# Windowed attention with late projections inside its steps and its probabilities in halves

**Profile.** How to read it: one execution, slowest core, us unless ns; L and a number is a source line. 1 busy time by engine, 2 the same in 40 slices (tenths; PEclk the granted TensorE clock), 3 DMA queues, 4 the chain that set the end, 5 groups by cost and what they waited for, 6 DMA issues and landing times.

```text
span 294.5 us, 7305 instructions; the slowest of 8 cores (285.7 to 294.5 us)
## 1 busy us (share of the span) xinstructions
PE 264.0 (90%) x2847; PEld 229.3 (78%) x2847; DVE 177.7 (60%) x456; ACT 119.4 (41%) x310; POOL 88.7 (30%) x169
## 2 busy tenths in 40 slices
PE   8979695889999799999999777997898999999992
PEld 3546564779899699999999445776688999999992
DVE  4418436726877364786556689578457655765552
ACT  3277430314333242423445726775542334333330
POOL 1287815107312110411225275364332005000000
PEclk9999976569999799999999897799999999999998
DMA  7897600005000000000002002000000000000001
GB/s 185 231 317 233 187 36 2 4 2 172 0 2 1 0 2 0 2 0 3 0 3 51 21 0 56 0 3 3 2 0 2 0 2 0 19 21 1 2 0 36
DMA packets 8017, 11.80 MB, mean 40 GB/s; under 512 B 1165, under 2 KB 3886, under 8 KB 7984
## 3 DMA queue, kind: packets, MB, share of 16 engines
q1 hardware_dynamic: 7260, 11.22, 13.3%
q10 hardware_dynamic: 724, 0.13, 0.2%
HBM read 9.90 MB, written 0.52 MB: 35 GB/s over the span
## 4 chain that ended last, share of the span: by engine, by line
PE 69%; DVE 13%; issue 5%; DMA 4%; ACT 3%; POOL 3%; SPq 0%; DVEq 0%; POOLq 0%; ACTq 0%
PE f_gate_ps L914 15%; PE f_out_ps L914 15%; PE f_up_ps L914 15%; DMA aa_stage<-in_pieces 4%; PE aa_qkv_ps L769 4%; PE f_misc_ps L1332 2%; PE at_yT_ps L1790 2%; PE aa_s_ps L784 2%; PE at_pT_ps L1767 2%; PE aa_att_ps L797 1%; ACT at_probsT L1603 1%; DVE f_up_ps L1093 1%; DVE keep_x L1077 1%; PE aa_att_ps L806 1%; DVE at_neg_max L1661 1%
## 5 line engine op out<-in xcount | busy, mean ns | idle before, releaser
L1019 ACT CAST f_mid_hi<-f_up_ps 128x256 fp32r<-128x256 f32 (+1 forms) x64 | 25.2, 393 | 67.9 <-DVE f_up_ps L1093 67.9
L1093 DVE TENSOR_TENSOR f_up_ps<-f_up_ps,f_silu 128x256 f32<-128x256 f32 (+1 forms) x64 | 29.2, 456 | 32.0 <-PE f_up_ps L914 30.5
L914 PE MATMUL f_out_ps<-keep_w_hi,f_mid_hi 128*128 128x256 f32 x144 | 41.4, 287 | 2.5 <-DVE f_mid_lo L1108 2.0
L1108 DVE TENSOR_TENSOR f_mid_lo<-f_up_ps,f_mid_hi 128x256 fp32r<-128x256 f32 (+1 forms) x64 | 28.7, 448 | 24.5 <-ACT f_mid_hi L1019 24.4
L1014 ACT ACTIVATE f_silu<-f_gate_ps 128x256 f32<-128x256 f32 (+1 forms) x64 | 25.9, 404 | 40.6 <-PE f_gate_ps L914 40.4
L421 POOL TENSOR_TENSOR keep_w_lo<-aa_stage,keep_w_hi 128x512 fp32r<-128x512 f32 x24 | 30.0, 1276 | 38.6 <-ACT keep_w_hi L416 38.6
L914 PE MATMUL f_out_ps<-keep_w_lo,f_mid_hi 128*128 128x256 f32 x144 | 40.7, 282 | 0.0
L914 PE MATMUL f_out_ps<-keep_w_hi,f_mid_lo 128*128 128x256 f32 x144 | 40.4, 280 | 0.0
L1077 DVE SCALAR_TENSOR_TENSOR keep_x<-f_out_ps,keep_w_fin,keep_x 128x256 f32<-128x256 f32 x72 | 33.6, 476 | 2.4 <-issue 1.8
L914 PEld LDWEIGHTS f_out_ps<-keep_w_hi,f_mid_hi 128*128 128x128 f32 x144 | 27.0, 188 | 4.2 <-DVE f_mid_lo L1108 3.9
L914 PEld LDWEIGHTS f_out_ps<-keep_w_hi,f_mid_lo 128*128 128x128 f32 x144 | 27.1, 188 | 0.0
(11 more groups left out here) (216 smaller groups left out, 623.3 us busy)
## 6 DMA issues: line engine op xcount, KB each, us to landing
aa_stage<-in_pieces SPq DMA_DIRECT2D x8, 768.0 KB, 10.0
aa_wa<-in_wa SPq DMA_DIRECT2D x1, 768.0 KB, 8.2
out<-keep_x SPq DMA_DIRECT2D x4, 128.0 KB, 1.8
keep_x<-in_x SPq DMA_DIRECT2D x1, 384.0 KB, 4.1
aa_lowA<-in_lowA SPq DMA_DIRECT2D x1, 384.0 KB, 17.3
aa_lowB<-in_lowB SPq DMA_DIRECT2D x1, 384.0 KB, 15.3
ab_w<-in_wb SPq DMA_DIRECT2D x1, 384.0 KB, 3.6
at_vw<-ab_v SPq DMA_DIRECT2D x4, 96.0 KB, 2.7
```

What stands on the lines that cost most here:

```text
L914: ins = pe.matmul(out_ap, a, b, start=(n == 1), stop=(n == 3 * len(pairs)))
L1019: act.copy(mid_hi[s % MIDS][:, cols], up_ps[k][:, cols]).then_inc(hi_done, 1)
L1093: dve.tensor_tensor(up_ps[k][:, cols], up_ps[k][:, cols], silu[k][:, cols], ALU.mult).then_inc(mid_done, 1)
L1108: dve.tensor_tensor(mid_lo[s % MIDS][:, cols], up_ps[k][:, cols], mid_hi[s % MIDS][:, cols].bitcast(F32), ALU.subtract).then_inc(lo_done, 1)
```

**Old kernel.**

| | us |
|---|---|
| time, median of 2 runs | 298.32 (298.23 to 298.4) |
| the profiled execution's own time | 296.31 |
| its span on the slowest core | 294.5 |
| PE busy | 264.0 (90%) |
| DVE busy | 177.7 (60%) |
| ACT busy | 119.4 (41%) |
| POOL busy | 88.7 (30%) |

**Task.**

```python
x = x + attn_a(layernorm(x)); x = x + ffn(layernorm(x))
x = x + attn_b(layernorm(x))        # the stage changed
x = x + ffn(layernorm(x))           # router weights first
...
# attn_b, per window chunk
q = rope(x @ Wq + bq); k, v = split(x @ Wkv + bkv); k = rope(k)
scores = q_c @ k_c.T * scale        # k_c: 16 meta keys and the window
scores = where(allowed, scores, -inf)
y = softmax(scores) @ v_c
return y @ Wo + bo
```

**Patch.** The late projections of tiles 3 and 4 are moved: scores of unit 1 come ahead of the projection of `late_a`; the projection of `late_b`, the cosine and sine products, the rotations and the key transposes move into steps 0 to 3. Exponentials, sums, reciprocals, normalization, transposes and copies of a unit's probabilities are done in two parts, one for each key head, each with its own semaphore count; `r_sum` gets two buffers. An output projection is one piece, its residual in the same step. The router's statistics, normalization and transposes move into the last three steps; its logits and the first expert pair come ahead of the last weighing, and the last output and its residual go into the first steps of the mixture. In the first mixture a wait is split over two steps.

```diff
 # experts: vector, tensor
+                if n < 2:
+                    before["dve_rest"][n](dve)
...
+                if n == 1:
+                    before["pe_rest"](pe)
...
-                    if pieces and s == 4 + late:
-                        pe.wait_ge(pieces.low_added, MERGED)
+                    if pieces and s in (4 + late, 5 + late):
+                        pe.wait_ge(pieces.low_added, MERGED - 1 + s - (4 + late))
...
 # attend_b: gpsimd
         def normalize(u):
             s = u % RING
-            pool.wait_ge(r_ready, u + 1)
-            pool.tensor_tensor(probs[s][:], probs[s][:], r_sum[:].unsqueeze(2).to_broadcast([P, N, KEYS]),
-                               ALU.mult).then_inc(p_ready, 1)
+            for m in range(M):
+                part = blocks(m)
+                pool.wait_ge(r_ready, u * M + m + 1)
+                pool.tensor_tensor(probs[s][:, part, :], probs[s][:, part, :],
+                                   r_sum[u % 2][:, part].unsqueeze(2).to_broadcast([P, CHUNKS, KEYS]), ALU.mult).then_inc(p_ready, 1)
         def step(i, j):
             u = i * U + j
-            if u == 0:
-                split_lo(pool, U, 0, 2 * U)
-                proj.pool_lo(late_b)
+            if u < 2:
+                proj.pool_sin((late_a, late_b)[u])
             if has(u, 1):
                 normalize(u + 1)
-            if u >= 1 and has(u, 4):
+            if has(u, 4):
                 split_lo(pool, i + 2, j, u + 4)
+            if u < 2:
+                proj.pool_lo((late_a, late_b)[u])
+            if u == NU - 3:
+                router.pool_scale()
...
 # attend_b: scalar (save_pT and exps in a loop over m as well)
         def step(i, j):
             u = i * U + j
             if has(u, 3):
                 save_qT(u + 3, 1 - j)
-            if u == 0:
-                proj.act_kT(late_a)
-                split_hi(act, U, 0, 2 * U)
-                exps(U)
-                proj.act_hi(late_b)
-            if u >= 1 and u + 2 == NU - 1:
+            if has(u, 2):
                 exps(u + 2)
             save_pT(u, j)
+            if u < 2:
+                proj.act_hi((late_a, late_b)[u])
+            if has(u, 4):
+                split_hi(act, i + 2, j, u + 4)
             if u == 1:
+                proj.act_kT(late_a)
+            if u == 3:
                 proj.act_kT(late_b)
-            if u >= 1 and has(u, 4):
-                split_hi(act, i + 2, j, u + 4)
             if u >= 1 and has(u, 3):
-                exps(u + 2)
-            if has(u, 4):
-                window(act, i + 2, j, u + 4)
+                window(act, *divmod(u + 3, U), u + 3)
+            if u == NU - 3:
+                act.activation(keep["warmed"][:], keep["idle"][:, 0:1], ACT.Silu)
+            if u == NU - 2:
+                router.act_hi(0)
...
 # attend_b: vector (sum_up in a loop over m as well)
         def step(i, j):
             u = i * U + j
             if j == 1 and i >= 1:
                 save_yT(i - 1)
-            if j == 1 and i >= 2:
-                residual(i - 2)
+            if u == 0:
+                proj.dve_cos(late_a)
             if has(u, 2):
                 find_max(u + 2)
                 subtract(u + 2)
-            if u == 0:
-                proj.dve_rotate(late_b)
+            if u == 1:
+                proj.dve_cos(late_b)
             if has(u, 1):
                 sum_up(u + 1)
+            if u < 2:
+                proj.dve_rotate((late_a, late_b)[u])
+            if u == NU - 2:
+                router.dve_normalize()
+            if u == NU - 1:
+                router.dve_lo(0)
+            if j == 1 and i >= 1:
+                residual(i - 1)
+            if u == NU - 3:
+                dve.wait_ge(x_added, router.n)
+                router.dve_statistics()
...
-        proj.dve_cos(late_a)
-        sum_up(0)
         find_max(1)
         subtract(1)
-        proj.dve_cos(late_b)
-        proj.dve_rotate(late_a)
+        sum_up(0)
         run(step)
-        dve.wait_ge(x_added, router.n)
-        router.dve_statistics()
-        router.dve_normalize()
-        residual(OWN_TILES - 2)
-        save_yT(OWN_TILES - 1)
-        router.dve_lo(0)
-        residual(OWN_TILES - 1)
...
 # attend_b: tensor (transpose_p in a loop over m as well)
             if u >= 1:
                 weigh_values(u - 1)
+            if j == 1 and i >= 1:
+                output(i - 1)
             if u == 1:
+                proj.pe_transpose_k(late_a)
+            if u == 3:
                 proj.pe_transpose_k(late_b)
-            if j == 0 and i >= 2:
-                output(i - 2, 1)
-            if j == 1 and i >= 1:
-                output(i - 1, 0)
             if has(u, 3):
                 transpose_q(pe, u + 3)
+            if u == 1:
+                proj.pe_project(late_b)
             if has(u, 1):
                 transpose_p(u)
-            if u == 0:
-                proj.pe_transpose_k(late_a)
+            if u == NU - 2:
+                pe.wait_ge(proj.kT_saved, TILES)
+                router.pe_transposes(0)
...
+        scores(1, 1, True)
         proj.pe_project(late_a)
-        scores(1, 1, True)
-        proj.pe_project(late_b)
         run(step)
-        weigh_values(NU - 1)
-        output(OWN_TILES - 2, 1)
-        pe.wait_ge(proj.kT_saved, TILES)
-        router.pe_transposes(0)
-        output(OWN_TILES - 1, 0)
-        output(OWN_TILES - 1, 1)
         router.pe_logits()
         first_pair(pe)
         router.pe_logits_back()
+        weigh_values(NU - 1)
```

More of the change, by code:

```diff
@@ L1441, in attend_b @@
     sums = t.sb("sums", [P, N])
-    r_sum = t.sb("r_sum", [P, N])
+    r_sum = [t.sb(f"r_sum{s}", [P, N]) for s in range(2)]
     yT = t.sb("yT", [P, RH, CHUNKS, CHUNK])
@@ L1474, in run, with blocks @@
                 step(i, j)
+    def blocks(m):
+        return slice(m * CHUNKS, (m + 1) * CHUNKS)
     def split_lo(pool, i, j, u):
@@ L1536, in head_pe, with save_yT, residual, output @@
         transpose_q(pe, s)
+    def save_yT(i):
+        dve = nc.vector
+        dve.wait_ge(o_ready, i * U + U)
+        if i >= 1:
+            dve.wait_ge(wo_ready, i)
+        dve.tensor_copy(yT[:].rearrange("p r c t -> p c r t"),
+                        yT_ps[:, 0:YW].rearrange("p (c r t) -> p c r t", r=RH, t=CHUNK)).then_inc(yT_saved, 1)
+    def residual(i):
+        dve = nc.vector
+        dve.wait_ge(wo_ready, i + 1)
+        dve.tensor_tensor(x_sb[:, FIRST_OWN + i, :], x_sb[:, FIRST_OWN + i, :], wo_ps[:, 0:D], ALU.add).then_inc(x_added, 1)
+    def output(i):
+        pe = nc.tensor
+        if i == 0:
+            pe.wait_ge(proj.qkv_saved, TILES)
+        else:
+            pe.wait_ge(x_added, i)
+        pe.matmul(wo_ps[:, 0:D], proj.ones[:], proj.bo[:], start=True, stop=False)
+        pe.wait_ge(yT_saved, i + 1)
+        for half in range(2):
+            ins = pe.matmul(wo_ps[:, 0:D], yT[:, half].rearrange("p c t -> p (c t)"), proj.wo[:, half, :],
+                            start=False, stop=(half == 1))
+        ins.then_inc(wo_ready, 1)
+    def last_residual(dve):
+        residual(OWN_TILES - 1)
+        dve.wait_ge(x_added, OWN_TILES)
     def sync(sp):
@@ L1565, in normalize @@
             s = u % RING
-            pool.wait_ge(r_ready, u + 1)
-            pool.tensor_tensor(probs[s][:], probs[s][:], r_sum[:].unsqueeze(2).to_broadcast([P, N, KEYS]),
-                               ALU.mult).then_inc(p_ready, 1)
+            for m in range(M):
[3 more added lines that the diff above has]
+                                   r_sum[u % 2][:, part].unsqueeze(2).to_broadcast([P, CHUNKS, KEYS]), ALU.mult).then_inc(p_ready, 1)
         def step(i, j):
             u = i * U + j
-            if u == 0:
-                split_lo(pool, U, 0, 2 * U)
-                proj.pool_lo(late_b)
+            if u < 2:
+                proj.pool_sin((late_a, late_b)[u])
             if has(u, 1):
                 normalize(u + 1)
-            if u >= 1 and has(u, 4):
+            if has(u, 4):
                 split_lo(pool, i + 2, j, u + 4)
-        proj.pool_sin(late_a)
+            if u < 2:
+                proj.pool_lo((late_a, late_b)[u])
+            if u == NU - 3:
+                router.pool_scale()
+        split_lo(pool, 1, 1, 3)
         normalize(0)
-        split_lo(pool, 1, 1, 3)
-        proj.pool_sin(late_b)
-        proj.pool_lo(late_a)
         run(step)
-        router.pool_scale()
     def scalar(act):
@@ L1598, in save_pT @@
         def save_pT(u, s):
-            act.wait_ge(pT_ready, u + 1)
             if u >= 2:
                 act.wait_ge(o_ready, u - 1)
-            act.copy(probsT[s][0:KEYS], pT_ps[0:KEYS, :].rearrange("p (n t) -> p n t", t=P)).then_inc(pT_saved, 1)
+            for m in range(M):
+                act.wait_ge(pT_ready, u * M + m + 1)
+                act.copy(probsT[s][0:KEYS, blocks(m)],
+                         pT_ps[0:KEYS, m * CHUNKS * P:(m + 1) * CHUNKS * P].rearrange("p (n t) -> p n t", t=P)
```

(43 more changed lines are left out.)

**After the run.** The edit cost 3.8% of the run time.

The changed kernel took 310.18 us in the median against 298.4 us: a ratio of 1.0375 (95% interval 1.034 to 1.0411), slower. Some executions of both kernels had one die at a lower clock and are left out of the ratio, so it is not the quotient of the two medians.

The account below looks back on a forecast made before the run. No engine alone bounds the second attention; VectorE and TensorE take turns. Start even, steady steps no gain, end 4.2 us less, minus 1 us for the last weighing and output: net gain 3.2 us, 295.1 us, likely 291.5 to 298.6.

Parts of the forecast that it names:

- The first wait of VectorE: Early second attention, 2.77 us behind the late projections: to shrink by 1 to 2 us, with unit 1's scores ahead.
- A new wait ahead of unit 4: Late projection behind key transposes, unit 4's key windows behind the second rotation: a new wait of 1 to 2 us.
- the start: Early second attention, up to unit 4: to come out even, give or take 2 us.
- the steady steps: Second attention's steps: halves shorten the way from exponential to copy but add VectorE reductions and reciprocals; no gain counted.
- The end: Last unit's maxima to first expert matmul: 14.7 us before, 10.5 us after, so 4.2 us less.
- The router's normalization: At the end, after the sums and router statistics: 0.8 us to normalize.
- from the router's transposes to the first expert matmul: At the end: 2.5 us from transposes to first pair, plus about 0.5 us for halves and waits between engines.
- The last weighing and output: Some 2 us of TensorE moved behind the first expert pair, priced at 1 us.
- The strongest other side: TensorE waits on the key chain in step 1, clock falls, unit 4 onward 5 us later: 300 us; no chance given.

**Why the prediction was wrong.**

The prediction was 295.1 us, a small gain, with a chance of 0.04 for slower by over 2%; the kernel took 310.18 us, 1.0375 times the kernel before. The main cause: the change put the key window of unit u + 3 (ScalarE's copy of the keys that the scores of that unit need) at the end of ScalarE's step u, where that of unit u + 4 had stood. With that, TensorE's scores wait for ScalarE's last work of a step, and ScalarE's first work waits for TensorE's query transposes of the same step: a ring of waits that comes back in each step, with 8.5 us of TensorE waiting for keys in four waits. With the windows, and the two copies of key transposes that feed them, put first in ScalarE's step and nothing else altered, the time was 1.0014 times that of the kernel before, and the stage, from unit 0's maxima to the first expert matmul, took 53.0 us in place of 65.9 (50.6 before the change). With the windows alone put late in the kernel before, the time was 1.054 times as long.

- The first wait of VectorE was to shrink by 1 to 2 us, as scores of unit 1 come ahead of the projection. It went from 2.77 us (for the late projection) to 1.71 us (for scores of unit 1), and the stretch from unit 0 to unit 3 from 16.3 to 14.9 us. This held.
- A new wait ahead of unit 4 was to cost as much as that gained, so that the start came out even within 2 us. Its two parts were named rightly, the late projection behind the key transposes (4.20 us of VectorE waiting) and the key windows behind the second rotation (2.98 us of VectorE waiting for scores), but they were mis-sized: the stretch from unit 3 to unit 4 grew by 6.7 us, from 6.8 to 13.5, and the whole start by 5.3. With the windows first it was 10.5 us, with the second late projection a step earlier as well 7.3 us.
- For the steady steps the prediction counted no gain, and no loss: this is the step that failed. The late window was looked at for unit 4 alone, as an affair of the start. It comes back in every step, and the stretch from unit 4 to unit 7 went from 12.8 to 23.5 us. ScalarE and VectorE were busy in it for about as long as before (10.5 and 11.8 us against 10.1 and 11.1), which says nothing here: what counts is the order in which TensorE and ScalarE wait for each other.
- The end, from the last unit's maxima to the first expert matmul, was to give 4.2 us. It gave 0.7 us, at a mean clock of 0.88, and 2.3 us (14.7 to 12.4) with the windows first, at 1.00. Two of its terms were too small. The router's normalization ran beside GpSimd's multiplication of the last halves and took 1.67 us, where 0.74 had been read from a stretch without one. And from the router's transposes to the first expert matmul, 4.0 us (210.75 to 214.76 with the windows first) stood in place of 2.5 and of 0.5 for halves and waits, as the last unit's transposes, a weighing and an output were put between. The last weighing and output, moved behind the first expert pair at a price of 1 us, cost less: from the first expert matmul to the end of the span it is 80.0 us in place of 79.4.
- The strongest other side was 300 us: TensorE waits for the key chain early, its clock falls, and unit 4 and all behind it start 5 us later. Counted from unit 0, unit 4 did come 5.3 us later, but with the two waits told above and not with a clock that fell far: it had a mean of 0.73 up to unit 4, against 0.78 before. It was much lower than before behind that, 0.68 from unit 4 to unit 7 against 1.00, and this came with the ring: with the windows first and the late projection still in step 1, the clock was again 0.73 up to unit 4, and 1.00 from unit 4 to unit 7. The Trainium skill, TensorE: Matmul & The Clock Gate, Part 1, gives two states of the clock gate, 1.2 and 2.4 GHz. This trace agrees, with stretches of 5 us at 0.50 (180 to 185 us) and at 1.00 (215 to 220 us); 0.68 is a mean of the two.
- Not counted at all was the split wait in the first mixture. Before, TensorE's first router transposes there waited for the merge of the last low-rank piece, by the view of its waits:

```profile
PE f_misc_ps L241 <- DVE aa_stage L444: 2.0, 1, 2.0
```

After, that wait is not there, the clock between 95 and 105 us is 1.00 in place of 0.83, and from its first to its last activation the first mixture takes 92.1 us, not 95.5. In all four kernels with the split wait it takes 91.3 to 92.1 us on every core. In the two without, the kernel before and the kernel before with late windows, it takes 95.2 to 96.2 us, but for one core of each with 93.6 us, where the wait of 2.0 us stands and the clock stayed at 1.00. This is read from the traces; the split wait was not run by itself. On the slowest cores unit 0's maxima start 1.9 us sooner for it all (162.57 against 164.50 us), so that with 15.3 us lost in the stage and 0.6 behind it the span grew by 14.0 us. The medians lie only 11.8 us apart, as the profiled execution of the kernel before was a quick one, 296.31 us against a median of 298.4.

What stays open: how much of the ring's cost is the low clock. No run had the whole ring at full clock. An estimate from the chain's turn of 7.2 us: its weighing and query transposes took 1.85 and 1.06 us where 1.09 and 0.66 us are seen at full clock, which leaves some 6 us of a turn, against 12.8 / 3 = 4.3 us for a step before. So the larger part of that turn's excess is the ring itself. One measured turn points the same way: with the windows late in the kernel before, the weighing and the query transposes behind unit 4's scores took 1.09 and 0.66 us, at full clock, only unit 5's scores were slow (1.11 us against 0.66), and the step from unit 4 to unit 5 took 6.6 us against 3.7 us in the kernel before. Open is also what makes up the 2.2 us that the steps from unit 4 to unit 7 keep with the windows first.

**What to carry to other kernels.**

When work in an in-order engine's step moves one unit later, ask for every unit who waits for it next, and follow that wait round until it comes back to the same engine: where the last work of one engine's step feeds the first of another's, and the reverse, the two run one after the other however little each is busy. Put operand preparations that other engines wait for at the front of a step, and long work that has a step to spare behind them. A wait that shows up at the start of a pipeline has to be priced in every turn, not once.

**What the runs showed of the hardware.**

VectorE's router normalization, 0.74 us for its two instructions before, took 1.67 us in the changed kernel beside GpSimd's multiplication (220.75 to 222.62 us), and ended at 222.76 us, just behind it; with the windows first it again took 1.67 us beside one. VectorE's product with the cosines, whose two inputs lie in SBUF, took 1.04 us where it started at 171.47 us beside a GpSimd multiplication (170.34 to 172.16 us), and 0.49 us at 184.47 us, where it started just ahead of one. The Trainium skill, GPSIMD Engine Reference, Specifications, says that GpSimd shares its SBUF interfaces with VectorE, with contention for VectorE instructions in a two-port mode or with two SBUF inputs. This trace agrees for two inputs by 1.04 us against 0.49 us; for the normalization it shows the longer time, 1.67 us against 0.74 us, but not in which mode it ran.
